# A masked attention layer on one core: first scores of the loop moved between the last target projections, and target rows recomputed by GpSimd instead of stored and loaded

**Trace summary.** One profiled execution on the slowest core, in us unless ns is written; L12 is line 12 of the kernel. 1 busy time (PEld: TensorE's weight loads), 2 busy tenths in 40 slices (PEclk: granted clock), 3 DMA queues, 4 the chain that ended last, 5 costly groups with the idle time before them and its releaser, 6 DMA issues.

```text
span 688.6 us, 14888 instructions
## 1 busy us (share of the span) xinstructions
PE 661.1 (96%) x5638; PEld 505.7 (73%) x5638; DVE 550.2 (80%) x1035; ACT 527.9 (77%) x804; POOL 253.7 (37%) x390
## 2 busy tenths in 40 slices
PE   4999699999999999999999999999999998999998
PEld 2555477777777777777777777777777776888887
DVE  6976588888888888888888888888888877746632
ACT  3556489999899899989998998999899964442541
POOL 3679236205503530550263055026304321322231
PEclk9999799999999999999999999999999999999999
DMA  9969930150050005005100600510060013020210
GB/s 299 350 155 225 357 90 1 31 163 9 10 177 16 2 19 175 10 9 171 24 1 15 178 10 9 162 31 1 12 243 10 9 39 100 1 93 1 91 62 31
DMA packets 36529, 58.38 MB, mean 85 GB/s; under 512 B 2510, under 2 KB 27883, under 8 KB 34283
## 3 DMA queue, kind: packets, MB, share of 16 engines
q1 hardware_dynamic: 36458, 57.44, 27.4%
HBM read 40.65 MB, written 10.49 MB: 74 GB/s over the span
## 4 chain that ended last, share of the span: by engine, by line
PE 79%; POOL 7%; issue 5%; DVE 4%; DMA 3%; ACT 1%; SPq 1%; POOLq 0%; DVEq 0%
PE score L1340 17%; PE pv L1370 17%; PE trB L1358 12%; PE trC L1358 11%; PE trA L1358 10%; POOL kst L678 2%; PE score L1465 2%; POOL probT L638 1%; POOL probT L623 1%; DMA ht_scr<-probT 1%; PE trA L1384 1%; PE pv L1492 1%; DVE probT L933 1%; PE trA L1492 1%; DMA htin<-ht_scr 1%
## 5 line engine op out<-in xcount | busy, mean ns | idle before, releaser
L1084 DVE CUSTOM_DVE_ANT_0 prob<-score,mask 128x1024 f32<-128x1024 f32 x256 | 302.4, 1218 | 21.6 <-PE score L1340 21.6
L827 ACT ACTIVATE prob<-prob,minrow 128x2048 f32<-128x2048 f32 x128 | 256.2, 2001 | 7.6 <-POOL minrow L703 5.6
L1340 PE MATMUL score<-kst,qst 128*128 128x512 f32 x512 | 183.9, 441 | 2.2 <-DVE minhalf L1084 2.2
L703 POOL TENSOR_SCALAR minrow<-minhalf 128x1 f32<-128x1 f32 x128 | 37.2, 291 | 303.3 <-DVE minhalf L1084 261.1
L646 POOL TENSOR_SCALAR mask<-mask 128x256 f32<-128x256 int32 x112 | 120.9, 1079 | 9.0
L1370 PE MATMUL pv<-probT,vals 128*32 128x256 f32 x2048 | 123.8, 382 | 0.0
L1358 PE MATMUL trB<-ident,prob 128*128 128x128 f32 x704 | 108.7, 277 | 2.0 <-ACT prob L827 1.2
L1358 PE MATMUL trC<-ident,prob 128*128 128x128 f32 x704 | 107.8, 276 | 0.1
L1358 PEld LDWEIGHTS trB<-ident,prob 128*128 128x128 f32 x704 | 83.1, 141 | 28.5 <-issue 8.8
L1358 PE MATMUL trA<-ident,prob 128*128 128x128 f32 x640 | 97.5, 275 | 3.4 <-DVE probT L1062 1.8
L1358 PEld LDWEIGHTS trC<-ident,prob 128*128 128x128 f32 x704 | 83.8, 141 | 19.7 <-ACT prob L827 6.2
(11 more groups left out here) (162 smaller groups left out, 806.4 us busy)
## 6 DMA issues: line engine op xcount, KB each, us to landing
mask<-in_adj SPq DMA_DIRECT2D x8, 2048.0 KB, 9.8
qst<-parts_scr SPq DMA_DIRECT2D x32, 256.0 KB, 9.9
kst<-qst SPq DMA_DIRECT2D x48, 128.0 KB, 3.5
parts_scr<-mask SPq DMA_DIRECT2D x6, 512.0 KB, 6.7
ctx_scr<-csum SPq DMA_DIRECT2D x16, 128.0 KB, 2.0
mask<-in_L_gnn_W SPq DMA_DIRECT2D x2, 1024.0 KB, 6.3
htin<-ht_scr SPq DMA_DIRECT2D x4, 512.0 KB, 5.8
mask<-in_x SPq DMA_DIRECT2D x4, 512.0 KB, 3.9
```

Of the source, the lines that this page charges most:

```text
L703: pool.tensor_scalar(minrow[:, t % (MR // 2):t % (MR // 2) + 1], minhalf[:, 2 * t % MR:2 * t % MR + 1], minhalf[:, (2 * t + 1) % MR:(2 * t ...
L827: act.activation(a, a, ACT.Exp, bias=minrow[:, t % (MR // 2):t % (MR // 2) + 1], scale=-1.0, accum_out=denrow[:, p % 2, c, h:h + 1]).then_ ...
L1084: dve.tensor_tensor_reduce(out=prob[:, (t + PR // 2) % PR, half * CH:(half + 1) * CH], in0=score[n % 2][:], in1=mask[:, p % 2, c, half * C ...
L1340: mm = pe.matmul(score[n % 2][:, k * GT:(k + 1) * GT], qst[:, p % 2, h, c * P:(c + 1) * P], kst[:, h, at:at + GT], start=True, stop=True)
```

**Starting point.**

- median of 3 runs: 690.9 us (689.95 to 691.88)
- the profiled execution's own time: 690.33 us
- its span in the trace: 688.6 us
- TensorE busy: 661.1 us, 96% of the span
- VectorE busy: 550.2 us, 80%
- ScalarE busy: 527.9 us, 77%
- GpSimd busy: 253.7 us, 37%

**Reference program.**

```python
h  = relu(layernorm(x))
hs = (layer_norm(h) * s1 + b1) masked; ht = (layer_norm(h_target) * s1 + b1) masked
q = (ht @ Wq + bq) / sqrt(32); k = hs @ Wk + bk; v = hs @ Wv + bv     # 8 heads of 32
probs = softmax(where(adj != 0, q @ k^T, -1e30))
ht = ht + masked((probs @ v) @ Wo + bo)
ht = layer_norm(ht) * s2 + b2, masked
return x + ht + gelu(ht @ W1) @ W2
```

**Modification.** The first head's four score blocks now stand between the projections of target groups 1 to 3 on TensorE, with their minima and first exponential between the splits on VectorE and ScalarE. For this the last three projections share one pair of banks, two transposes move to other banks, the last source group's keys are stacked head by head (three DMAs for each of the first heads, with the first head's queries loaded between), and GpSimd's own copies of those keys come ahead of the last `root` instead of behind it. `scale` and the stores to `ht_scr` are gone; in the tail GpSimd normalises and scales the raw target rows in `htin` (`residual`), and VectorE's residual sum waits for that.

```diff
-PLACE was (t + PR // 2) % PR
+PLACE = (0, 1, 3, 2)
...
 # GpSimd
-            def scale(k):
...
-                    pool.tensor_tensor(t, t, s1_bc, ALU.mult).then_inc(s_sc, 1)
+            def residual(g):
+                k = TARGETS[g]
+                pool.wait_ge(s_w1, 16)
+                pool.wait_ge(s_htin, 16 * (g + 1))
+                for j in range(GB):
+                    pool.tensor_scalar(htin[:, j, :], htin[:, j, :], mv_h[:, k, j, 0:1], rstd_h[:, k, j:j + 1],
+                                       ALU.subtract, ALU.mult).then_inc(s_cen, 1)
+                for j in range(GB):
+                    pool.wait_ge(s_cen, GB * g + j + 1)
+                    pool.tensor_tensor(htin[:, j, :], htin[:, j, :], s1_row[:], ALU.mult).then_inc(s_res, 1)
...
-                if k == SOURCES[1]:
-                    scale(0)
-            stack_own(LAST_SOURCE, len(STEPS))
-            for k in range(LAST_SOURCE + 1, len(STEPS)):
-                scale(k)
+                if k == LAST_SOURCE + 2:
+                    stack_own(LAST_SOURCE, k + 1)
...
+            residual(0)                       # behind the loop
...
             norm3(0)
+            residual(1)
             for g in range(NG):
                 gelu_low(g)
                 if g + 1 < NG:
                     norm3(g + 1)
                 add_x(g)
+                if g + 2 < NG:
+                    residual(g + 2)
...
 # SyncE
-            load_queries(sp, 0, 0)
-            stack_keys(LAST_SOURCE)
-            store_target(0)
+            stack_last(0)
...
+            load_queries(sp, 0, 0, slice(0, 1), s_q0)
+            stack_last(1)
+            load_queries(sp, 0, 0, slice(1, H))
+            stack_last(2)
+            stack_last(3)
             for k in range(LAST_SOURCE + 1, len(STEPS)):
                 store_queries(k)
-                store_target(k)
...
-                    sp.dma_start(htin[:], rows(ht_scr, g + 1)).then_inc(s_htin, 16)
+                    sp.dma_start(htin[:], rows(h_target, g + 1)).then_inc(s_htin, 16)
...
 # TensorE
+        TURN_BANK = (0, 0, 0, 0, 0, 0, 4, 4)
+        PROJECTION_BANK = (2, 6, 2, 6, 2, 6, 6, 6)
...
             project(5, 0)
+            ...                               # waits for keys, own copies and queries of head 0
+            scores(0, 0)
             turn(6)
             project(5, 1)
+            scores(0, 1)
             project(6, 0)
+            scores(0, 2)
             turn(7)
             project(6, 1)
+            scores(0, 3)
             project(7, 0)
             project(7, 1)
+            turn_probs(0, 0, 0)
...
 # ScalarE
+            high(5, 0)
+            high(5, 1)
+            high(6, 0)
+            exps(0, 0)
+            high(6, 1)
+            high(7, 0)
+            high(7, 1)
+            copy_full(0, 0, 1)
...
 # VectorE
-                    dve.wait_ge(s_hts, 16 * NG)
...
+            masked_min(0, 0)
+            low(5, (0,))
+            shift(6)
+            masked_min(0, 1)
+            low(5, (1,))
+            masked_min(0, 2)
+            low(6, (0,))
+            shift(7)
+            masked_min(0, 3)
+            low(6, (1,))
+            low(7)
+            copy_full(0, 0, 0)
...
-                    dve.wait_ge(s_htin, 16 * (g + 1))
+                    dve.wait_ge(s_res, tb + 1)
```

More of the change, by code:

```diff
@@ L82, in program @@
         ctx_scr = nc.dram_tensor("ctx_scr", (D, N), F32).ap()
-        ht_scr = nc.dram_tensor("ht_scr", (N, D), F32).ap()
         kst = sb("kst", [P, H, N], F32R)
@@ L97, in program @@
         htin = sb("htin", [P, GB, D])
+        s1_row = sb("s1_row", [P, D])
+        mv_t = sb("mv_t", [P, 2 * NG, GB, 2])
+        rstd_t = sb("rstd_t", [P, 2 * NG, GB])
         ident = sb("ident", [P, P])
@@ L123, in program @@
         spare = probT[:, 1, :, :].rearrange("p b t -> p (b t)")
-        s1_bc = spare[:, 0:D]
-        wqkv = spare[:, D:D + 3 * DC * D].rearrange("p (w c n) -> p w c n", w=3, c=DC)
-        ofs = D + 3 * DC * D
+        wqkv = spare[:, 0:3 * DC * D].rearrange("p (w c n) -> p w c n", w=3, c=DC)
+        ofs = 3 * DC * D
         wo_early = spare[:, ofs:ofs + DC * D].rearrange("p (c n) -> p c n", c=DC)
@@ L145, in program @@
         ofs = 12 * GB
[L146 to L149, removed]
+        mv_x = small_f[:, ofs:ofs + NS * GB * 2].rearrange("p (k b s) -> p k b s", k=NS, s=2)
+        ofs += 2 * NS * GB
+        eps_x, var_h, root_h, mean_r, nbias_h, nmean_x = (
             small_f[:, ofs + a * NS * GB:ofs + (a + 1) * NS * GB].rearrange("p (k b) -> p k b", k=NS)
-            for a in range(7))
+            for a in range(6))
+        mv_h, rstd_h = mv_t[:, :, :, :], rstd_t[:, :, :]
         w12 = mask[:, 0, :, :]
@@ L198, in program @@
         s_rows = sem("mask_and_biases_loaded")
-        s_w1 = sem("ln1_loaded")
+        s_w1 = sem("ln1_scale_loaded")
         s_wq = sem("query_weights_loaded")
@@ L226, in program @@
         s_xn = sem("normalised")
-        s_sc = sem("scaled")
+        s_cen = sem("residual_normalised")
+        s_res = sem("residual_scaled")
         s_tp = sem("rows_transposed")
@@ L235, in program @@
         s_parts = [sem(f"parts_stored{r}") for r in range(FR + 2)]
-        s_kst = [sem(f"keys_stacked{g}") for g in range(NG)]
+        s_kst = [sem(f"keys_stacked{g}") for g in range(NG - 1)]
+        s_klast = [sem(f"last_keys_stacked{hh}") for hh in range(HG)]
         s_own = sem("keys_copied_in_own_quadrant")
@@ L242, in program @@
         s_qst = [sem(f"queries_stacked{b}") for b in range(2)]
-        s_hts = sem("targets_stored")
+        s_q0 = sem("first_head_queries_stacked")
         s_htin = sem("targets_loaded")
@@ L350, in program @@
         SOURCES = [k for k, (kind, _) in enumerate(STEPS) if kind == "s"]
+        TARGETS = [k for k, (kind, _) in enumerate(STEPS) if kind == "t"]
         LAST_SOURCE = SOURCES[-1]
@@ L389, in stored_until, with turn_bank @@
             return [len([q for q in QUERY_SLOTS[:n] if q == r]) for r in range(FR + 2)]
+        TURN_BANK = (0, 0, 0, 0, 0, 0, 4, 4)
+        PROJECTION_BANK = (2, 6, 2, 6, 2, 6, 6, 6)
         def projection(k, m):
-            return bank[(2, 6)[k % 2] + m]
+            return bank[PROJECTION_BANK[k] + m]
+        def turn_bank(k, c):
+            return bank[TURN_BANK[k] + c]
         QUADRANTS = (0, 0, 1, 1)
@@ L403, in load_adj, with load_queries @@
                 adj[bass.ds(pair * PAIR, PAIR), :].rearrange("(b p) n -> p b n", p=P)).then_inc(s, 16)
-        def load_queries(sp, pair, b):
+        def load_queries(sp, pair, b, heads=slice(0, H), s=None):
             for quad in range(4):
                 sp.dma_start(
-                    qst[HD * quad:HD * (quad + 1), b, :, :].bitcast(F32),
+                    qst[HD * quad:HD * (quad + 1), b, heads, :].bitcast(F32),
                     parts_scr[QUADRANTS[quad], :, bass.ds(pair * PAIR, PAIR)].rearrange(
-                        "(h d) n -> d h n", d=HD)).then_inc(s_qst[b], 16)
+                        "(h d) n -> d h n", d=HD)[:, heads, :]).then_inc(s_qst[b] if s is None else s, 16)
         @block.sync
@@ L433, in _ @@
             load_weights(2, Wv, s_wv)
-            sp.dma_start(s1_bc, ln1_scale.rearrange("(a d) -> a d", a=1).to_broadcast([P, D])).then_inc(s_w1, 16)
             load_rows(3)
@@ L442, in _, with stack_quarter, stack_keys @@
                 load_rows(k)
-            def stack_keys(k):
+            def stack_quarter(k, hh, turn, s):
                 g = STEPS[k][1]
                 r = slice_of(k, 0) % FR
+                quad = (hh + turn) % 4
+                sp.dma_start(
+                    kst[HD * quad:HD * (quad + 1), hh:H:HG, g * GT:(g + 1) * GT].bitcast(F32),
+                    kring[HD * hh:HD * (hh + 1), r:r + DC, KEY_QUADRANTS[quad], :].bitcast(F32)
+                ).then_inc(s, 16)
+            def stack_keys(k):
                 sp.wait_ge(s_lo, DC * (k + 1))
@@ L453, in stack_keys, with stack_last @@
                     for hh in range(HG):
[L454 to L458, removed]
+                        stack_quarter(k, hh, turn, s_kst[STEPS[k][1]])
+            def stack_last(hh):
+                sp.wait_ge(s_lo, DC * (LAST_SOURCE + 1))
+                for turn in range(1, 4):
+                    stack_quarter(LAST_SOURCE, hh, turn, s_klast[hh])
             def store_queries(k):
@@ L467, in store_queries @@
                         split_halves(k, c).bitcast(F32)).then_inc(s_parts[slot_of(k, c)], 16)
-            def store_target(k):
-                sp.wait_ge(s_sc, GB * targets_until(k))
-                sp.dma_start(rows(ht_scr, STEPS[k][1]), tokens(k)).then_inc(s_hts, 16)
             store_queries(0)
@@ L492, in _ @@
                 sp.wait_ge(s_parts[r], 16 * n)
-            for g in range(1, NG, 2):
-                sp.wait_ge(s_kst[g], 16 * 3 * HG)
+            sp.wait_ge(s_kst[1], 16 * 3 * HG)
+            for hh in range(HG):
+                sp.wait_ge(s_klast[hh], 16 * 3)
             sp.wait_ge(s_own, HG * NG)
```

(85 more changed lines are left out.)

**Predicted.** The tail's chain through the target rows' load, now with GpSimd's pass before VectorE's sum, was to set the loss: -2 us at the start plus 13 us in the tail, +11 us, about 702 us, range 692 to 707 us.

**Outcome.** Run time went up by 2.8%.

The change made the kernel slower: 710.56 us (709.27 to 711.77, 4 runs) against 691.39 us (689.95 to 692.25, 4 runs), a ratio of 1.0283 with a 95% interval of 1.0265 to 1.0302. That is 19.2 us more by the medians. The prediction was slower, 702 us, with a range of 692 to 707 us: the direction is right and the loss was larger than the range allowed.

What follows compares the result with a forecast made beforehand.

Steps and rivals of the forecast that it cites:

- The start gains 2 us: Loop's start: stores' 5.50 us stall goes, but the new order keeps part; gain put at 2 us, 5.50 us at best.
- One of the two ways forecast for giving back: Loop's start: GpSimd's four key copies, 4.32 us, precede the last root, so ScalarE's last normalise begins about 4 us later.
- The other way: Loop's start: the last three projections share one pair of banks, so each waits for the splits of the one before.
- The 5.50 us wait was all that dropping the stores could give: Loop's start: VectorE and ScalarE stand still 5.50 us until the ht_scr stores land; the gain is 5.50 us at best.
- Each group's sum ends about 5 us later, three groups lose 13 us: Tail: GpSimd's 7.3 us pass precedes each sum, about 0.5 us left behind it; three groups lose 4 to 5 us each.
- The first group's rows were forecast to cost nothing: Tail, group 0: its target rows are loaded early, so GpSimd's pass over them costs nothing.
- The strongest way to the other side: Start gives back the whole 5.50 us and TensorE's queued products hide most of GpSimd's tail pass, which leaves 687 us.

**Why the prediction had the direction right and the loss too small.**

The main cause of the loss is GpSimd's pass over the target rows in the tail: four tensor-scalar operations and four products for each group of 512 rows. It stands between the landing of each group's rows and VectorE's residual sum, on the chain that sets the end. With the pass left out (and so the layer norm missing from the residual) and all else of the change kept, the kernel took 686.78 us instead of 710.56 us, and the tail was as long as before.

- **The start gains 2 us, since VectorE's wait of 5.50 us for the stores of the target rows goes and the new order gives part of it back.** Right in direction and size. The loop's first product with the values came 2.87 us earlier (91.04 to 88.17 us). With the old order kept and only scales and stores dropped it came at 85.50 us: 5.54 us gained by the dropped work, 2.67 us given back by the order. One of the two ways forecast for giving back shows: GpSimd's four key copies (4.31 us) stand ahead of its last root, ScalarE's last normalise waits 3.72 us for it, and TensorE stands still 4.33 us before the next projection. The normalise starts at 61.30 us, 4.02 us later than in the old order with scales and stores dropped (57.28 us), but only 1.80 us later than in the kernel before, from which the prediction had counted 4 us. The other way, projections in one pair of banks that wait for the splits, shows one wait of 0.4 us. The projection behind the 4.33 us took 3.75 us, where such a one takes 1.88 us: the granted clock was 0.80 over 57 to 69 us, partly at the lower of its two levels (1.2 and 2.4 GHz), behind the idle time. What the clock adds to the 2.67 us was not separated.
- **The 5.50 us wait was all that dropping the stores could give.** Wrong in its make-up, though the size agrees. In the kernel with the old order VectorE's wait ahead of its first eviction fell from 5.50 to 1.27 us. Another 2.2 us come from before it: GpSimd's scaling of the first target group, 2.78 us, stood on the chain ahead of a root, and without it TensorE's later projections began earlier (55.11 instead of 57.32 us).
- **Each group's sum ends about 5 us later, three groups lose 13 us.** This is the step that failed: the mechanism was right and the term was mis-sized. The tail lost 24.06 us: 8.55, 6.46, 8.08 and 0.97 us in the four stretches that GpSimd's powers (the inverse roots of the second layer norm, one for each group) mark off. By its own figures the term is 3 x 5.1 = 15 us; that it was taken at 13 us was given no reason. Two parts of it were too small besides.
  - The pass took 7.6 to 8.0 us, not 7.3: a tensor-scalar operation on 128x256 takes 1.23 us (1.08 us was assumed), a product 0.71 to 0.92 us.
  - The sums don't hide behind the products. The prediction left 0.5 us of them behind the pass; in fact they ended 1.7 to 3.9 us behind it. From the first operation on the landed rows to the last sum's end the three groups took 9.69, 11.53 and 9.65 us, against 2.00, 2.72 and 2.72 us before: 23.4 us. These hold nearly all of the tail's loss, in sum; in single stretches the two differ by up to 2.4 us.
  - The first group's rows were forecast to cost nothing, and VectorE did not wait for them: its 24.4 us of waits for GpSimd are those of the three other groups.
- **What the sums met.** A sum that started beside GpSimd's products took 4.70 us; it ended 0.29 us after GpSimd's last low part of the GELU. With the low parts moved to VectorE the longest sum took 2.25 us and ended 0.29 us after the last product, and the kernel took 707.27 us, 3.3 us less, although VectorE did two more operations per group. With the products left out, the sum beside two low parts still took 2.67 us, until 0.29 us after their end, and those beside tensor-scalar operations 0.71 us. So in these runs two-input operations of GpSimd, one after the other, hold up VectorE's sums, which read two tensors from SBUF. The Trainium skill, page SBUF — State Buffer, section "SBUF: two separate sides", says that VectorE, in an operation with two inputs in SBUF, and GpSimd, in one that reads SBUF, share one pair of ports, that whichever starts first holds it for its whole instruction and that the other waits fully. The trace agrees with the waiting of the 4.70 us sum, which here went on through five instructions. It does not agree beside tensor-scalar operations: with the products left out, a sum ran from 617.56 to 618.27 us while GpSimd's operation was recorded from 617.44 to 618.67 us.
- **Little slack.** In the kernel before, TensorE waited 1.1 us in all for VectorE or ScalarE in the tail. The chain that ended last passed through the load and the sums of the third group; in the second and fourth it ran through TensorE, at work without a gap. After, TensorE waited 7.4 us for GpSimd's low parts and 5.4 us for VectorE's.
- **The clock of TensorE, for which the prediction had no term.** In the changed kernel the granted clock fell to 0.66 over 590 to 600 us and 0.62 over 630 to 640 us, behind these waits; that is a mix of its two levels, 1.2 and 2.4 GHz. Over 570 to 700 us it was 0.89, and 0.98 with the products left out. From the first power to the last addition of `x` TensorE was busy 109.5 of 112.3 us before and 120.6 of 136.4 us after, so 11 of the 24 us are busy time that grew and 13 are idle. Little of the 11 us lies on the chain: beside the 23.4 us up to the last sums, the steps from a last sum to the next power grew by 2.0 us on VectorE and GpSimd, those from a power to the first operation on the next rows shrank by 2.3 us as TensorE had less work queued by then, and the last stretch, in which no pass stands, grew by 0.97 us at a clock of 0.95. What the tail would take at the full clock was not measured.
- **The length of the pass is what counts.** With its four products left out, 2.8 to 3.2 us in each of three groups, the kernel took 700.33 us, 10.2 us less.
- **The strongest way to the other side, 687 us with the pass hidden behind TensorE's queue**, did not happen: of the pass and the slower sums those 2.3 us were hidden. The time of 686.78 us with the pass left out shows what the rest of the change was worth, 4.3 us.

**What to carry to other kernels.**

Replacing a store and a load by recomputing on an idle engine is cheap only where the recomputed data is not awaited: here the load stayed on the chain and 8 us of GpSimd's work were put behind it, three times. The single buffer is not what kept the loads late. For the third and fourth groups it was free when the sums before ended, at 592.61 and 631.10 us, and the next load was issued at 614.54 and 651.96 us: SyncE's program puts it behind the store of the output rows and the load of `x`, and GpSimd's puts the pass behind the additions of `x`. Whether an earlier load and an earlier pass would hide it was not tried. Count the latency from landing to the consumer's last result, not the engine's spare time, and take into the sum what the two engines do to each other while both work in SBUF. Measure the halves of a change apart: dropping scales and stores gained 5.5 us at the start, and the reordering that was put with it cost 2.7 us.

**What was not expected of the hardware.**

One VectorE operation of 128x256, 0.47 us undisturbed, took 4.70 us through five GpSimd instructions in a row (three products, two low parts). In two other groups of the same kernel the same four sums took turns with GpSimd's products, at a median of 0.94 to 0.95 us each, and from the first operation on the rows to the last sum's end such a group took 1.8 to 1.9 us less (9.69 and 9.65 against 11.53 us). In the kernel with the old order at the start and the new tail, two groups were held up (11.53 and 11.52 us) and one took turns (9.64 us). Which of the two happens was not settled.
